# Causal mask of a second attention: moved from GpSimd selects on the probabilities to TensorE matmuls on the scores, for every diagonal tile

### Which function is being tuned?

```python
qkv = jnp.einsum('bsd,de->bse', x, W_qkv)
q, k, v = jnp.split(qkv, 3, axis=-1)
q, k = _layernorm(q, q_scale), _layernorm(k, k_scale)
# 16 heads of 8
scores = jnp.einsum('bshd,bthd->bhst', q / jnp.sqrt(Hd).astype(q.dtype), k)
future = jnp.triu(jnp.ones((S, S), dtype=bool), 1)
scores = jnp.where(future[None, None, :, :], jnp.finfo(scores.dtype).min, scores)
attn = jax.nn.softmax(scores, axis=-1)
ctx = jnp.einsum('bhst,bthd->bshd', attn, v)
out = jnp.einsum('bsd,de->bse', ctx.reshape(B, S, D), W_out)
```

### What does the change do?

`MASK_ON_PE` goes: the second matmul is issued for the diagonal tiles of all units, the 224 selects of GpSimd go, and "V" waits for the exponentials alone.

```diff
@@ GpSimd
                 elif step[0] == "R":
                     split_piece(step[1], step[2])
-                if step[0] != "E":
-                    continue
-                tt, off, diag = exp_groups(attention_units(True)[step[1]], True)[step[2]]
-                if diag and step[1] < MASK_ON_PE:
-                    pool.wait_ge(sm("p1"), n + 1)
-                    blk = PR[:, n % NSLOT, off:off + P]
-                    pool.affine_select(out=blk, in_=blk, compare_op=ALU.is_ge, fill=0.0, base=0,
-                                       pattern=[[1, P]], channel_multiplier=-1).then_inc(sm("pmask"), 1)
-                n += 1
@@ TensorE, "E"
-                        masked = a == 1 and diag and u >= MASK_ON_PE
+                        masked = a == 1 and diag
                         mm = pe.matmul(score_bank(n)[:, 0:CH - off], KSof(b, tt * P)[0:ROWS, 4 * g + i, tl:tl + P],
                                        QS[0:ROWS, 2 * b + c, 4 * g + i, off:CH], start=True, stop=not masked)
                         if masked:
                             mm = pe.matmul(score_bank(n)[:, 0:P], maskb[:, :], identb[:, :], start=False, stop=True)
@@ TensorE, "V"
-                        if a == 1 and diag and u < MASK_ON_PE:
-                            diags += 4
-                            pe.wait_ge(sm("pmask"), diags)
                         pe.wait_ge(sm(f"p{a}"), pv + 4)
```

More of the change, by code:

```diff
@@ L41 @@
 FP = 4
-MASK_ON_PE = 14
 MASKED = -1e30
```

### What did one profiled run look like?

One profiled execution on the slowest core, in us unless ns is written; L12 is line 12 of the kernel. 1 busy time (PEld: TensorE's weight loads), 2 busy tenths in 40 slices (PEclk: granted clock), 3 DMA queues, 4 the chain that ended last, 5 costly groups with the idle time before them and its releaser, 6 DMA issues.

```text
span 817.3 us, 11920 instructions
## 1 busy us (share of the span) xinstructions
PE 701.0 (86%) x3819; PEld 285.2 (35%) x3819; DVE 620.3 (76%) x1626; ACT 408.3 (50%) x819; POOL 144.5 (18%) x454
## 2 busy tenths in 40 slices
PE   5885999999999759889382988999999999895995
PEld 4331222223332143444152532333333343333542
DVE  7674888998988356779965976878889874506798
ACT  4722288887888714120060245267777778661100
POOL 1004212120211000000003245512222223510000
PEclk9895599999999968879786587689999999877798
DMA  4123032210000000000006411243100000000001
GB/s 133 28 56 96 20 83 65 65 29 14 15 15 13 10 7 1 12 1 0 0 1 160 115 44 46 78 102 85 38 9 8 8 8 8 16 13 8 1 0 52
DMA packets 17344, 29.91 MB, mean 37 GB/s; under 512 B 5097, under 2 KB 13561, under 8 KB 16121
## 3 DMA queue, kind: packets, MB, share of 16 engines
q1 hardware_dynamic: 17186, 29.03, 13.9%
q10 hardware_dynamic: 96, 0.13, 0.1%
HBM read 18.25 MB, written 6.16 MB: 30 GB/s over the span
## 4 chain that ended last, share of the span: by engine, by line
PE 57%; DVE 26%; DMA 5%; issue 5%; ACT 3%; POOL 2%; SPq 1%; ACTq 0%; DVEq 0%; POOLq 0%
PE PS L943 15%; PE PS L890 14%; PE PS L923 14%; DVE X L1287 7%; DVE MX L1388 4%; ACT PR L1041 2%; DVE XD L1432 2%; DVE st L1120 2%; PE PS L813 2%; PE PS L893 2%; PE PS L761 1%; DVE XN L1130 1%; SPq L330 1%; DMA QSA<-KSB 1%; PE PS L635 1%
## 5 line engine op out<-in xcount | busy, mean ns | idle before, releaser
L1388 DVE TENSOR_REDUCE MX<-PS 128x1 f32<-128x512 f32 (+3 forms) x560 | 341.9, 668 | 88.9 <-PE PS L890 44.1
L1041 ACT ACTIVATE PR<-PS 128x512 f32<-128x512 f32 (+3 forms) x640 | 301.2, 539 | 126.4 <-PE PS L923 114.2
L890 PE MATMUL PS<-KSB,QSA 72*128 72x512 bf16 (+3 forms) x640 | 228.4, 387 | 15.9 <-issue 7.1
L923 PE MATMUL PS<-QSA,KSB 75*128 75x512 bf16 (+3 forms) x640 | 221.5, 368 | 6.8 <-ACT PR L1041 4.9
L943 PE MATMUL PS<-PR,V 128*16 128x512 f32 (+3 forms) x1280 | 157.4, 561 | 8.8 <-POOL PR L590 4.3
L923 PEld LDWEIGHTS PS<-QSA,KSB 75*128 75x128 bf16 x640 | 61.5, 101 | 187.1 <-ACT PR L1041 126.5
L890 PEld LDWEIGHTS PS<-KSB,QSA 72*128 72x128 bf16 x640 | 66.5, 104 | 77.0 <-DVE MX L1388 25.3
L590 POOL TENSOR_SCALAR_AFFINE_SELECT PR<-PR 128x128 f32<-128x128 f32 x224 | 62.8, 293 | 141.9 <-ACT PR L1041 137.0
L1287 DVE SCALAR_TENSOR_TENSOR X<-PS,SEL,X 128x128 f32<-128x128 f32 x256 | 71.3, 344 | 3.3 <-PE PS L761 1.4
L761 PE MATMUL PS<-We,XD 128*128 128x512 f32 x128 | 66.4, 652 | 4.2 <-DVE X L1287 4.1
L970 ACT ACTIVATE XD<-PS 128x512 f32<-128x512 f32 x24 | 17.7, 764 | 99.0 <-PE PS L607 96.7
(11 more groups left out here) (189 smaller groups left out, 607.9 us busy)
## 6 DMA issues: line engine op xcount, KB each, us to landing
QSA<-scr_q SPq DMA_DIRECT2D x18, 384.0 KB
KSB<-scr_k SPq DMA_DIRECT2D x12, 384.0 KB
XD<-OG SPq DMA_DIRECT2D x124, 32.0 KB
scr_q<-XD SPq DMA_DIRECT2D x24, 128.0 KB, 2.4
QSA<-scr_q SPq DMA_DIRECT2D x12, 192.0 KB
scr_k<-XN SPq DMA_DIRECT2D x12, 128.0 KB, 2.4
KSB<-scr_k SPq DMA_DIRECT2D x6, 192.0 KB
X<-in_L_attn_queries SPq DMA_DIRECT2D x2, 512.0 KB, 3.8
```

The lines of the kernel that those rows point to most:

```text
L890: mm = pe.matmul(dst[:, o:o + w], QS[0:SHIFT_ROW, 2 * b + c, 4 * g + i, s0:s0 + P], KSof(b, t0)[0:SHIFT_ROW, 4 * g + i, tl:tl + w], start= ...
L923: mm = pe.matmul(score_bank(n)[:, 0:CH - off], KSof(b, tt * P)[0:ROWS, 4 * g + i, tl:tl + P], QS[0:ROWS, 2 * b + c, 4 * g + i, off:CH], st ...
L1041: act.activation(PR[:, n % NSLOT, off:CH], score_bank(n)[:, 0:CH - off], ACT.Exp)\
L1388: dve.tensor_reduce(MX[:, u % 2, t0 // CH, st, i0:i0 + nh], bank(m % 4)[:, 0:nh * w].rearrange("p (i t) -> p i t", i=nh), AX, ALU.max)\
```

### How fast was the old version?

| what | before |
|---|---|
| median of 3 runs (lowest to highest) | 821.26 us (820.06 to 821.94) |
| the profiled execution: its time, its span | 819.04 us, 817.3 us |
| busy, share of the span | PE 86%, DVE 76%, ACT 50%, POOL 18% |
| selects (L590), first and last start | 224 of 293 ns, 62.8 us in all; 463.8 and 719.6 us |
| mean granted TensorE clock, 490 to 520, 520 to 550, 550 to 700 us | 0.81, 0.68, 1.00 |
| 598 to 680 us, four `c == 1` units: wait of PEld at L943 for the selects | 2.2 us, 8 times |
| 598 to 680 us: wait of PEld at L923 for ScalarE's exponentials | 20.7 us, 36 times |
| 466 to 557 us: waits of PE and PEld at L943 for the selects | 4.3 and 7.8 us, 4 and 10 times |

### Faster or slower?

Change in run time: -0.88%.

| | before | after |
|---|---|---|
| median (20 runs each) | 820.84 us | 812.84 us |
| lowest to highest | 818.04 to 828.87 us | 810.1 to 820.78 us |
| the profiled execution: its time, its span | 819.04, 817.3 us | 810.65, 808.9 us |
| mean granted clock of it | 0.863 | 0.880 |

The ratio after to before is 0.9912, 95% interval 0.9893 to 0.9931: 0.9% faster. By the ratio that is 7.2 us, by the two medians 8.0 us.

The account below looks back on a forecast made before the run. The prediction took TensorE, tied to ScalarE by three score banks, to bound the causal attention. Masks +9 us, selects -5 us and earlier splits -1 us gave +3 us, or 824 us, range 817 to 829 us.

Parts of the forecast that it names:

- The gain from the removal: Causal attention, 462 to 722 us: selects off the chain win 5.2 us, earlier splits of the maxima perhaps 1 us.
- The list of waits: "V" matmuls' waits for selects, 13.6 + 4.3 = 17.9 us; two thirds, 12.1 us, lie in 466 to 557 us.
- The cost of the mask matmuls: 224 mask matmuls on TensorE in the attention take about 15 us, of which 61%, 9 us, lies on the chain.
- the 2.2 us of waits that the forecast set against it: Steady units, 598 to 680 us: 2.2 us of waits in four units against 64 masks x 0.06 = 3.8 us.
- 58.0 us of waits for exponentials: TensorE waits 58.0 us for exponentials to free a score bank; the masks' cost off the chain is absorbed there.
- GpSimd's own time was taken as free: GpSimd's 62.8 us of selects are otherwise free time; its earlier splits of the maxima are worth perhaps 1 us.
- early waits would turn into others: In 466 to 557 us DMAs and VectorE's maxima also hold the chain, so much of 12.1 us becomes other waits.
- The clock: Units before 550 us run at a clock of 0.7 to 0.8, raising the masks' 13.4 us to about 15 us.
- The strongest other way named: Early in the stage, all 17.9 us won, masks cost 13 to 15 us less absorption: about 816 us; faster had 0.30.

### Why was the prediction wrong?

The forecast was 824 us, slower by 3 us; the kernel became faster by 0.9%, 820.84 to 812.84 us. The attention has 16 units (a batch, a chunk of 512 queries, four heads). The main cause is that GpSimd's selects, which zeroed the forbidden probabilities, are gone at the two ends of the stage, units 0 to 3 and 12 to 13. Early, the selects delayed what stood behind them in GpSimd's queue; late, they were themselves delayed there, and TensorE waited for them. With the masks moved to TensorE in units 0 to 3 alone the kernel took 813.26 us (ratio 0.9915), in units 12 and 13 alone 813.3 us (0.9927), and in units 4 to 11 alone 824.77 us (1.0069). These three add up to the whole.

- **The gain from the removal** was forecast as 6 us: 5.2 us for the selects' 2.0% of the chain, and 1 us for GpSimd's earlier splits. This step failed. The two ends won 0.85% and 0.73% of the time, 7.0 and 6.0 us, already less what the masks cost there. The share of an operation in the chain tells how long the chain ran through it, not what else stood behind it.
- **The list of waits** for the selects was summed as 13.6 + 4.3 = 17.9 us. That counts the same waits twice: the 4.3 us are matmuls and the 13.6 us their weight loads, at the same moments, as here before unit 1's last "V" (the matmul of probabilities by values):

```profile
494.44 0.15 PEld L943 LDWEIGHTS PS<-PR,V 128*16 128x16 f32 x8 [2.87 <-POOL PR L590]
494.44 0.63 PE L943 MATMUL PS<-PR,V 128*16 128x128 f32 x8 [1.96 <-POOL PR L590]
```

- **The cost of the mask matmuls** was forecast as 9 us of the 13 to 15 us that they take TensorE's stream. In the eight middle units it is 5.2 us for 128 masks, where 128 x 0.06 us is 7.7 us: a share of 68% against the 61% assumed. With masks added there and selects and waits kept, the middle took as long (171.50 us) as without them (171.48 us), so 5.2 us is the masks' cost alone, and the 2.2 us of waits that the forecast set against it were worth nothing. This step held in the middle, and there the change makes the kernel slower, as forecast. Its reason, that the rest is absorbed by 58.0 us of waits for exponentials, was read from the weight loads; the "E" (score) matmuls themselves waited for them for 2.0 us in the whole stage.
- **Late**, the wait that mattered was in no row of the list that names the selects: it was booked as "issue". In 708 to 712 us TensorE was busy for 1.2 us. Until 710 it waited for exponentials, and then for 1.94 us for selects that stood behind the split of the last row maxima on GpSimd. The clock was at half from 710 to about 727 us, and unit 13 took 12.93 us instead of 8.13. Every profile in which "V" waited for those selects shows this, 12.91 to 12.95 us, and every one without the wait 8.13 or 8.14 us, also with the selects still on GpSimd and unread. How much of the 4.8 us is the gap and how much the clock, no run separates.
- **GpSimd's own time was taken as free**, its earlier splits worth perhaps 1 us. This step failed most plainly. Early in the stage its selects share a queue with the splits of the next chunk's queries and keys. SyncE's transfers of these splits stand ahead of the one that brings unit 2 its row maxima, the shift rows. With 64 unused selects put back in units 0 to 3 of the changed kernel, and no matmul waiting for them, it took 820.3 us (ratio to before 1.0017): TensorE waited 7.1 us for the shift rows, where the changed kernel waits 1.2, and its clock was at half until about 517 us. The Trainium skill (TensorE: Matmul & The Clock Gate, "Architectural detail: the array is 16× 32×32, not 1× 128×128") calls GpSimd's queue strict FIFO; the trace agrees, each split piece starts after the selects ahead of it, the last one at 497.00 us with selects and at 491.37 us without.
- **That early waits would turn into others** was right as a worry and wrong as a sum. There are two limits there that ended together before, the "V" matmuls' wait and the late shift rows, and taking away only the first wins nothing (the 820.3 us above). The change takes away both.
- **The clock** was in the sum only as a price of the masks. With the masks added and selects and waits kept, the kernel took 820.9 us (ratio 1.001) and not the 5 us more that the middle units lose; its clock in 470 to 515 us was 0.94 to 1.00 where it had been 0.72 to 0.94. With more matmuls early the clock stayed up, and that gave back about what they cost later. That this is the clock's doing is read from the profiles; no run set the clock by itself.
- The strongest other way named, about 816 us, was right in kind: real delays behind the selects early in the stage. That it came near the 812.84 us is in part luck, since it was summed from waits counted twice and had neither the transfer nor the late fall of the clock.

Open is how the early gain divides between the two limits. GpSimd's queue alone, without the "V" matmuls' wait, brings back the whole delay. Whether that wait alone would do the same is not shown, as a kernel with the waits but with prompt splits was not tried. Nor is it shown which part of the unused selects delays the splits, their own 0.29 us each or their wait for the exponentials.

### What carries over to other kernels?

An engine that is idle for 80% of the time can still set the pace where its queue holds something urgent: before its work is priced at nothing, look at what stands behind that work in the same queue, and behind what that feeds in the next engine's queue. Look for such places at the ends of a stage as well as in its steady middle; here the middle alone said slower, and the ends decided. The runs suggest a mix that none of them tried: masks on TensorE in units 0 to 3 and 12 to 15, selects in units 4 to 11. If the two ratios add up as they did here, it would take some 808 us, an estimate from 0.9915 and 0.9927.

### What did the runs show of the hardware?

- TensorE was busy for 1.12 of 2.00 us in 708 to 710 us, and from 710 us its clock was at half. It stayed there until about 727 us although TensorE was busy again for most of that time (2.00 of 2.00 us in 712 to 714, 718 to 720 and 720 to 726 us, 1.84 and 1.67 of 2 in between). Unit 13 lost 4.8 us to the gap and the clock together.
- TensorE and ScalarE are bound to each other by three score banks. In a steady unit 16 extra matmuls of 0.06 us, 0.96 us together, cost 0.85 us where the unit had taken 20.32 us, and 0.41 and 0.48 us where it had taken 20.76 and 20.70. Hardly any or about half was absorbed, though the weight loads wait for ScalarE for 5 us per unit.
- Adding 224 mask matmuls without taking anything away left the time where it was, 820.94 us before and 820.9 with them, at a mean clock in the profiles of 0.863 and 0.882.
